# Rounding the last layer's weights earlier, and a last quarter worked group by group

## What was changed

The pack `ffn` is loaded ahead of W1. ScalarE sums the magnitudes after the first attention; TensorE totals both sizes after the first output projection, and VectorE makes the steps before the experts are chosen. POOL scales and clips both weights right after its work for the expert choice, and the third pass, the subtraction with the change to bf16, is ScalarE's (`whole`). The second attention shifts both groups before it normalises either, takes the values later and divides the last copies between two engines. The last quarter is worked group by group: root, maximum, reciprocal and unit have one column each, rows are kept in float32 with the rounding constant in them until after the transpose, and the copy out of PSUM subtracts it. Warming matmuls and the order of some fills are set anew.

```diff
@@ -311,34 +311,28 @@
-    def vector(self, dve, values_copied, sums_alone=False):
+    def vector(self, dve):
         copy = self.nc.vector.tensor_copy
-        self.shift(dve, 0)
-        self.normalise(dve, 0)
-        dve.wait_ge(values_copied, 1)
-        self.shift(dve, 1)
-        self.normalise(dve, 1)
+        for p in range(GROUPS):
+            self.shift(dve, p)
+        for p in range(GROUPS):
+            self.normalise(dve, p)
         self.copy_sums(dve, copy, 0, 1)
         self.copy_turned(dve, copy, 1, 1)
-        if not sums_alone:
-            self.copy_sums(dve, copy, 1, 1)
-    def scalar(self, act, copy_values, meanwhile=None, sums_alone=False):
+        self.copy_sums(dve, copy, 1, 1)
+    def scalar(self, act, copy_values):
         copy = self.nc.scalar.copy
         self.scalar_exp(act, 0)
+        self.scalar_exp(act, 1)
         copy_values()
         self.copy_turned(act, copy, 0, 0)
         self.copy_turned(act, copy, 0, 1)
-        self.scalar_exp(act, 1)
-        if meanwhile is not None:
-            meanwhile()
         self.copy_sums(act, copy, 0, 0)
         self.copy_turned(act, copy, 1, 0)
         self.copy_sums(act, copy, 1, 0)
-        if sums_alone:
-            self.copy_sums(act, copy, 1, 1)
...
                 in_turn("sums0")
                 in_turn("choice")
+                in_turn("ffn")
                 w1_in_turn(0)
                 in_turn("w2")
                 in_turn("experts")
                 w1_in_turn(1)
-                in_turn("ffn")
                 load(sp, "attention1")
...
+                def total_sizes(k, columns):
+                    pe.wait_ge(sums_cleared, 2)
+                    pe.wait_ge(w_measured, columns.stop)
+                    for c in range(columns.start, columns.stop):
+                        last = nc.tensor.matmul(ps[:, 0, k:k + 1], all_ones[:, :], w_sums[:, c:c + 1],
+                                                start=c == columns.start, stop=c == columns.stop - 1)
+                    last.then_inc(w_totalled, 1)
+                total_sizes(0, slice(0, 2))
+                total_sizes(1, slice(2, 3))
                 await_pack(pe, "choice")
-                stay_warm(7, 7)
+                stay_warm(6, 7)
                 for p in range(GROUPS):
                     norm1.tensor(pe, p)
                 stay_warm(2, 7)
...
                 await_pack(pe, "experts")
                 await_pack(pe, "w2")
-                stay_warm(1, 5)
                 fill(1)
                 biases(0)
+                stay_warm(1, 6)
                 fill(2)
                 second(0)
+                stay_warm(1, 6)
                 fill(3)
                 turn_weights(2)
                 second(1)
@@ -868,9 +874,9 @@
                 fill(FILLS, 1)
                 fill(FILLS + 1)
                 second(3)
+                fill(FILLS + 2)
+                biases(1)
                 second(4)
-                biases(1)
-                fill(FILLS + 2)
                 turn_shares()
...
-                total_sizes(0, slice(0, 2))
                 stay_warm(8, 5)
                 for p in range(GROUPS):
                     norm2.tensor(pe, p)
@@ -925,21 +921,20 @@
                 pe.wait_ge(k1_parts, 1)
                 nc.tensor.matmul(head_columns(4), held["fold"][:, :], k1_roped[:, :], start=True, stop=True).then_inc(
                     k1_folded, 1)
-                total_sizes(1, slice(2, 3))
-                stay_warm(1, 0)
+                stay_warm(3, 0)
                 pe.wait_ge(q1_ready, 1)
                 pe.wait_ge(k1_ready, 1)
                 attn1.scores(pe, 0)
                 pe.wait_ge(w_scaled, 6)
-                values(xnT2, held["wv1"], v1_done)
+                stay_warm(3, 7)
                 attn1.scores(pe, 1)
                 pe.wait_ge(attn1.shifted, 1)
-                stay_warm(5, attn1.BANK[0] + 3)
+                values(xnT2, held["wv1"], v1_done, bank=SECOND_VBANK)
+                stay_warm(7, 0)
...
                 attn1.turn(pe, 0)
-                stay_warm(2, attn1.sums_bank(0))
+                stay_warm(2, 2)
                 pe.wait_ge(v1_ready, 1)
                 attn1.weighted_sums(pe, 0)
-                stay_warm(4, 0)
                 attn1.turn(pe, 1)
...
-                stay_warm(18, 7)
-                for p in range(GROUPS):
+                pe.wait_ge(w_whole, 1)
+                for p in range(GROUPS):
+                    stay_warm((10, 5)[p], 3)
                     pe.wait_ge(x_quantised, p + 1)
                     for a in range(2):
-                        last = nc.tensor.transpose(bank_bf16(EC, 2 + p, 2 * GT)[:, a * GT:(a + 1) * GT],
-                                                   xq[:, p, a * EC:(a + 1) * EC], held["identb"][0:GT, 0:GT])
+                        last = nc.tensor.transpose(ps[0:EC, 3, (2 * p + a) * GT:(2 * p + a + 1) * GT],
+                                                   xq[:, p, a * EC:(a + 1) * EC], ident[0:GT, 0:GT])
                     last.then_inc(x_turned, 1)
-                pe.wait_ge(w_rounded, 3)
-                for p in range(GROUPS):
+                    stay_warm(1, 0)
                     pe.wait_ge(x_copied, p + 1)
                     for n in (1, 0):
                         for a in range(2):
                             last = nc.tensor.matmul(ps[0:GT, 4 + 2 * p + n, :], xqT[p][:, a * GT:(a + 1) * GT],
                                                     w_q[0][:, a, n * FF:(n + 1) * FF], start=a == 0, stop=a == 1)
                         last.then_inc(up_done, 1)
-                stay_warm(20, 3)
-                for p in range(GROUPS):
+                for p in range(GROUPS):
+                    stay_warm((19, 4)[p], 1)
                     pe.wait_ge(y_quantised, p + 1)
                     for a in range(4):
-                        last = nc.tensor.transpose(bank_bf16(128, 2 + p, 4 * GT)[:, a * GT:(a + 1) * GT],
-                                                   yq[:, p, a * 128:(a + 1) * 128], held["identb"][0:GT, 0:GT])
+                        last = nc.tensor.transpose(ps[:, 2 + p, a * GT:(a + 1) * GT],
+                                                   yq[:, p, a * 128:(a + 1) * 128], ident[0:GT, 0:GT])
                     last.then_inc(y_turned, 1)
-                    pe.wait_ge(w_rounded, 6)
+                    stay_warm(2, 4)
+                    pe.wait_ge(w_whole, 2)
                     pe.wait_ge(y_copied, p + 1)
...
+                def sizes(column, w, rounded):
+                    await_pack(act, "ffn")
+                    act.wait_ge(sums_cleared, 1)
+                    nc.scalar.activation(rounded, w, ACT.Abs,
+                                         accum_out=w_sums[0:w.shape[0], column:column + 1]).then_inc(w_measured, 1)
+                for a in range(2):
+                    sizes(a, held["w_in"][:, a, :], w_q[0][:, a, :])
+                sizes(2, held["w_out"].rearrange("p a n -> p (a n)"), w_q[1][:, :, :].rearrange("p a n -> p (a n)"))
...
+                def whole(k, w):
+                    act.wait_ge(w_rounded, 2 * k + 2)
+                    act.wait_ge(pads0, 2)
+                    nc.scalar.activation(w_q[k][:, :, :], w, ACT.Identity,
+                                         bias=minus_round[0:w.shape[0], 0:1]).then_inc(w_whole, 1)
...
-                for a in range(2):
-                    sizes(a, held["w_in"][:, a, :], w_q[0][:, a, :])
+                whole(0, held["w_in"])
...
-                sizes(2, held["w_out"].rearrange("p a n -> p (a n)"), w_q[1][:, :, :].rearrange("p a n -> p (a n)"))
+                whole(1, held["w_out"])
                 act.wait_ge(k1_folded, 1)
                 nc.scalar.copy(KT1[:, :], head_columns(4)).then_inc(k1_ready, 1)
                 preload(ACT.Exp, 3)
-                attn1.scalar(act, values1, sums_alone=True)
-                preload(ACT.Sqrt, 4)
-                for p in range(GROUPS):
...
+                def root_y(p):
+                    act.wait_ge(y_squared, p + 1)
+                    nc.scalar.activation(y_root[:, p:p + 1], y_ss[:, p:p + 1], ACT.Sqrt, bias=held["eps"][0:GT, 1:2],
+                                         scale=1.0 / FF).then_inc(y_rooted, 1)
+                root_x(0)
                 copy_x(0)
+                root_x(1)
+                preload(ACT.Silu, 5)
+                silu(0)
                 copy_x(1)
-                silu(0)
                 silu(1)
                 preload(ACT.Sqrt, 6)
-                squares(0)
-                squares(1)
-                act.wait_ge(y_squared, GROUPS)
-                nc.scalar.activation(y_root[:, :], y_ss[:, :], ACT.Sqrt, bias=held["eps"][0:GT, 1:2],
-                                     scale=1.0 / FF).then_inc(y_rooted, 1)
+                for p in range(GROUPS):
+                    squares(p)
+                    root_y(p)
                 for p in range(GROUPS):
                     act.wait_ge(y_turned, p + 1)
```

(119 more changed lines are left out.)

13 lines of the change are left out of this document (3 added, 10 removed).

## The program it belongs to

```python
def _L1_attn_ref(x, norm_scale, norm_bias, W_attn, b_attn, W_proj, b_proj, sinks, rezero):
    ...
    y = (y @ W_proj + b_proj) * rezero
    return y

def _L1_ffn_ref(x, w_in, g_in, w_out, g_out):
    def rmsnorm(x, g):
        return x * jax.lax.rsqrt(jnp.mean(x * x, axis=-1, keepdims=True) + EPS_NORM) * g

    def activation_quant(x):
        scale = 127.0 / jnp.maximum(jnp.max(jnp.abs(x), axis=-1, keepdims=True), EPS_Q)
        return jnp.clip(jnp.round(x * scale), -128, 127) / scale

    def weight_quant(w):
        scale = 1.0 / jnp.maximum(jnp.mean(jnp.abs(w)), EPS_Q)
        return jnp.clip(jnp.round(w * scale), -1, 1) / scale
    ...
    h = bitlinear(x, w_in, g_in)
    up, gate = jnp.split(h, 2, axis=-1)
    y = jax.nn.silu(gate) * up
    return bitlinear(y, w_out, g_out)
```

## Where the time went without the edit

| | |
|---|---|
| median of three runs | 117.15 us (116.72 to 117.59) |
| the profiled execution: its own time | 117.49 us |
| its span on the slowest core (core 6) | 115.7 us |
| spans of all cores | 112.0 to 115.7 us |
| mean granted TensorE clock by core | 0.959 to 0.979 |
| share of the span: TensorE matmul, VectorE, ScalarE, POOL | 87%, 60%, 49%, 28% |
| chain that ended last: PE, DVE, POOL, ACT, issue | 51%, 18%, 15%, 11%, 4% |
| warming matmuls on zeros, busy | 24.2 us |

### Profiler output for the unedited kernel

The page is one execution under the profiler, slowest core; times in us unless marked ns, Lnnn a source line. Parts: engine busy times, 40 slices in busy tenths (PEclk is TensorE's granted clock), DMA queues, the critical chain, the costliest instruction groups (busy, mean ns, idle before and its releaser), DMA issues.

```text
span 115.7 us, 3475 instructions; the slowest of 8 cores (112.0 to 115.7 us)
## 1 busy us (share of the span) xinstructions
PE 100.6 (87%) x1505; PEld 70.3 (61%) x1516; DVE 69.0 (60%) x167; ACT 57.3 (49%) x109; POOL 32.4 (28%) x52
## 2 busy tenths in 40 slices
PE   5999899989999998899999987996978888949831
PEld 2567499878964657577787756655875464424320
DVE  5000702567875599896398689264457742967981
ACT  5000430767104559656586799176063627459520
POOL 8001388000000058000400000003999996004000
PEclk9999999999999999855999999999999999999995
DMA  3883633729319097283000000000000000000001
GB/s 73 204 261 130 210 90 130 269 99 331 103 47 346 22 312 313 55 321 158 6 0 6 0 6 0 6 0 0 0 6 0 0 3 6 0 0 8 0 0 38
DMA packets 2490, 10.29 MB, mean 89 GB/s; under 512 B 537, under 2 KB 1066, under 8 KB 1834
## 3 DMA queue, kind: packets, MB, share of 16 engines
q1 hardware_dynamic: 2472, 10.06, 26.0%
q10 hardware_dynamic: 2, 0.00, 0.0%
HBM read 9.95 MB, written 0.11 MB: 87 GB/s over the span
## 4 chain that ended last, share of the span: by engine, by line
PE 51%; DVE 18%; POOL 15%; ACT 11%; issue 4%; DVEq 0%; POOLq 0%
PE banks L792 9%; PE banks L840 6%; PE banks L667 6%; POOL w_in_rounded L1436 5%; PE banks L595 5%; PE banks L704 4%; ACT hidden L1049 4%; POOL pack_ffn_f L1427 3%; POOL pack_ffn_f L1432 3%; PE banks L684 3%; POOL w_out_rounded L1436 2%; ACT L604 2%; PE banks L750 2%; PE banks L804 2%; DVE hidden L1212 2%
## 5 line engine op out<-in xcount | busy, mean ns | idle before, releaser
L595 PE MATMUL banks<-zeros 128*128 128x512 bf16 x92 | 24.2, 393 | 2.4 <-DVE zeros L1121 1.2
L1049 ACT ACTIVATE hidden<-banks 128x864 f32<-128x864 f32 (+1 forms) x22 | 18.2, 866 | 6.9 <-PE banks L792 6.3
L1212 DVE TENSOR_TENSOR hidden<-hidden,weights_by_expert 128x1728 f32<-128x1728 f32 x8 | 15.6, 1958 | 5.3 <-ACT hidden L1049 5.3
L595 PEld LDWEIGHTS banks<-zeros 128*128 128x128 bf16 x103 | 9.6, 101 | 10.8 <-DVE zeros L1121 1.2
L792 PE MATMUL banks<-z_by_head,w_by_row 17*128 17x144 f32 x256 | 13.0, 320 | 0.8 <-ACT hidden L1049 0.6
L604 ACT ACT_TABLE_LOAD x10 | 12.8, 1283 | 1.4 <-PEq L1628 1.3
L792 PEld LDWEIGHTS banks<-z_by_head,w_by_row 17*128 17x128 f32 x256 | 10.2, 199 | 4.1 <-ACT hidden L1049 2.6
L840 PE MATMUL banks<-hidden,pack_w_f 128*16 128x144 f32 x256 | 11.0, 316 | 0.6 <-DVE hidden L1205 0.6
L1427 POOL TENSOR_SCALAR pack_ffn_f<-pack_ffn_f,w_inverse 128x192 f32<-128x192 f32 (+1 forms) x6 | 3.8, 653 | 23.4 <-DVE w_units L1257 23.4
L138 ACT ACTIVATE ln_rstd<-ln_mean_var,pack_first_f 72x1 f32<-72x1 f32 x6 | 1.8, 292 | 15.7 <-DVE ln_mean_var L107 15.6
L103 DVE BATCH_NORM_STATS2 ln_stats<-banks 72x6 f32<-72x192 f32 x6 | 2.1, 356 | 12.2 <-PE banks L667 8.9
(11 more groups left out here) (180 smaller groups left out, 173.5 us busy)
## 6 DMA issues: line engine op xcount, KB each, us to landing
w_by_row<-in_w_half_dram SPq DMA_DIRECT2D x2, 1024.0 KB, 5.5
pack_ffn_f<-in_pack_ffn_f_dram SPq DMA_DIRECT2D x1, 1760.0 KB, 9.3
pack_attention_f<-in_pack_attention_f_dram SPq DMA_DIRECT2D x1, 1452.5 KB, 5.8
pack_w_f<-in_pack_w_f_dram SPq DMA_DIRECT2D x1, 1024.0 KB, 5.5
pack_sums_f<-in_pack_sums_f_dram SPq DMA_DIRECT2D x1, 656.0 KB, 4.5
pack_qkv_f<-in_pack_qkv_f_dram SPq DMA_DIRECT2D x1, 594.0 KB, 7.9
pack_choice_f<-in_pack_choice_f_dram SPq DMA_DIRECT2D x1, 512.0 KB, 3.2
x_and_tok_w<-in_emb_dram SPq DMA_DIRECT2D x1, 504.0 KB, 7.1
```

Of the source, the lines that this page charges most:

```text
L595: nc.tensor.matmul(ps[:, bank, :], zeros[:, 0:128], zeros[:, :], start=True, stop=True)
L1049: nc.scalar.activation(hidden[:, at:at + width].rearrange("p (b n) -> p b n", b=banks), ps[:, bank:bank + banks, 0:run], ACT.Gelu_apprx_ta ...
L1212: nc.vector.tensor_tensor(own, own, spread(wt[:, HH * h:HH * (h + 1), :], 2, 3), ALU.mult).then_inc(mult_done, 2)
```

## Measured

Change in run time: +11.3%.

| | before | changed kernel |
|---|---|---|
| median | 117.37 us (116.72 to 117.66, 4 runs) | 130.47 us (129.35 to 131.24, 4 runs) |
| ratio, 95% interval | | 1.113 (1.102 to 1.125) |
| profiled execution: spans of the cores | 112.0 to 115.7 us | 116.3 to 128.0 us |
| mean granted clock by core | 0.959 to 0.979 | 0.893 to 0.984 |
| VectorE's first multiplication of the loop starts, core 6 | 45.75 | 49.24 |

The kernel is 13 us slower. The last four rows are differences of start times in the two timelines of core 6, the slowest in both; they account for the growth of its span: 3.5 + 9.5 - 2.2 + 1.5 = 12.3 us (128.0 - 115.7).

What follows compares the result with a forecast made beforehand. POOL, not the attention beside it, was taken to bound the kernel between 80 and 97.5 us; 117.15 - 2.8 + 0.5 + 0.75 = 115.6, less 0.8 for the clock, gave 114.8 us, range 112.4 to 117.0.

Steps and rivals of the forecast that it cites:

- moving the rounding into the expert loop: Between 80 and 97.5 us: POOL rounds some 30 us earlier, so only the projections set the last quarter's start, 2.4 us off.
- a chance to win: Slowest core, 49 to 55 us: two warming matmuls may prevent half clock; up to 3 us back, 0.8 counted.
- a fall elsewhere: New gaps in the last quarter or loop drop the clock: 3 us more, 118.6; slower by over 1% given 0.10.
- The totals ahead of norm1: Between first output projection and norm1: both size totals take about 0.8 where one warming matmul goes, costing 0.5 us.
- The gain behind the loop: Up to the last quarter: 2.4 us from earlier rounding, 0.3 from one size total, 0.1 from attention order; 2.8 off.
- The last quarter grows: Last quarter, worked in staggered groups: it starts later and the last quantised row comes later by some 0.75 us.

## Afterwards

### Why the prediction was wrong

Forecast was 114.8 us, a gain of 2%; measured were 130.5, a loss of 11% (ratio 1.113, interval 1.102 to 1.125).

**The step that failed: moving the rounding into the expert loop was booked as free.** The forecast only asked what the move takes off the path between the second attention and the last quarter. It did not ask what works beside POOL at the new place: VectorE's multiplications of `hidden` by the expert weights, which have both inputs in SBUF. They blocked one another. The first two multiplications took 5.4 us instead of 2.0, TensorE waited 2.5 us for them, and its granted clock then stood at half (1.2 GHz) until as late as 77 us; from the first multiplication to the end of the loop core 6 took 39.0 us instead of 29.4. This is the main cause. The kernel before with nothing but twelve added POOL passes of those shapes, reading and writing a spare tile in the loop, took 125.4 us (ratio 1.061, interval 1.047 to 1.074) with the same 5.4 us; with the same passes as memsets, which read nothing, it took 117.9 us (1.000, 0.997 to 1.003). The changed kernel with the rounding held back until after the loop took 124.6 us, and its multiplications 2.0 us again. The Trainium skill, "SBUF — State Buffer", section "Who interferes with whom", states this pair: a VectorE instruction with two SBUF inputs contends with a POOL instruction that reads SBUF, and not with one that only writes it. The traces agree, 5.4 us against 2.0.

**The clock was taken as a chance to win, and it carried most of the loss.** The step held that two more warming matmuls might spare the 3 us that core 6 lost at half clock between 49 and 55 us, and counted 0.8 of them; a fall elsewhere was the rival, priced at 3 us. Two matmuls of 0.2 us on either side of a wait of 2.5 fill nothing of it. With twelve of them in that wait the changed kernel took 125.3 us although VectorE stayed blocked, and cores that kept the clock ran the loop in 29.6 us. With nothing blocked and the clock kept, the loop took 26.8 us when the rounding was held back. Blocking at full clock thus costs 2.8 us; the rest, up to 9.5 us on a core, is the clock.

**The earlier load was booked as free too:** the sum has no term for it. But with the load order alone changed the kernel took 119.6 us (ratio 1.021, 1.010 to 1.033). In the last microseconds of the load of 1760 KB, or just behind it, TensorE stops for up to 3.1 us in a row of small matmuls, on seven of eight cores, and on none in the kernel before (in two other kernels without the early load two cores stop, for 1.4 us at most). It waits for a block of instructions. In all 40 such stops of the eight traced kernels TensorE goes on 1.2 to 1.5 us after a block of 16 KB has landed on the queue that the profile calls `instruction`, and with the early load that block sets out at 23.8 to 27.8 us instead of 22.7 to 24.8. The Trainium skill, "Runtime: NRT & Kernel Launch", section "Instruction fetch mechanics", says that an engine's sequencer fetches the next block of instructions over a DMA queue of its own. The traces agree, by the 1.2 to 1.5 us of those 40 stops. That the load is what delays the block is likely by these times, and not shown. On core 6 of the changed kernel the loop begins 3.5 us later than before.

**The totals ahead of norm1** were priced at 0.5 us and cost nothing: from the end of the first projection to the first gelu of the loop both kernels take 9.86 us on core 6 (34.87 to 44.73, 38.36 to 48.22). The warming matmul that gave way was waiting time.

**The gain behind the loop was real, and smaller.** Forecast 2.8 us, measured 2.2 (22.3 to 20.1 us from the end of the loop to the last quarter, on every core to within 0.2). POOL's wait is gone; but the last quarter cannot start at the end of the projection as assumed, since VectorE copies the second group's sums first, a copy that the change moved to it from ScalarE, and is 1.0 us late (107.28 to 108.30). The move into the loop was not needed for this gain: with the rounding held back until after the loop, the same stretch took 20.1 us too.

**The last quarter grows by 1.5 us, forecast 0.75.** Up to the last quantised row the forecast was about right (0.6 us later, counted from the quarter's start). The missing 0.9 lie behind it. The chain of waits of core 6:

```profile
122.73 0.49 PE banks L973 x4
123.22 0.86 PE banks L589 x4
124.09 0.27 PE banks L966 x4
```

Four warming matmuls (L589) stand ahead of the second group's transposes (L966). The rows are ready at 123.27, the matmuls are done at 124.09: 0.8 us on the path to the end. The forecast had no term for this. It is read from the trace; no run left them out.

**What stays open.** With the rounding held back one core still lost its clock, from 48 to 72 us, after a stretch in which TensorE was busy 2.11 of 3 us; another core with 2.11 of 3 kept it. And in the changed kernel half clock lasts 3 us on one core and 24 on three others, although TensorE is busy 3.00 of 3 us in each full stretch of it. No run tells what decides either. The kernel before can lose its clock so too: in one of its 24 executions one core has a granted clock of 0.899 and a span of 124.0 us. And with memsets in place of the reading passes one core's loop took 33.2 us at half clock for 10 us, after a stop for a late block of instructions. So a blocked wait makes the long fall common, and is not its only way in. That is why undoing the main cause gave back 6 us on the metric and about 8 on the median of the core spans (122.7 to 115.0 us, where the kernel before has 114.0).

### What to carry to other kernels

Before moving work to an idle engine, list what its neighbours do there, instruction by instruction: here VectorE operations with two SBUF inputs and a POOL that reads SBUF blocked one another, while memsets did not. Then ask whether the work has to go there at all: put after the loop, it was still out of the way of the last quarter. Price a move by what it does to the engine that waits next, its clock included: 3.4 us of blocking became 9.5 us of loop. And a filler ahead of a wait is free only while the wait is longer than the filler.

### What the runs showed of the hardware

- Blocking shows as longer instructions, not as waits, and on both sides: a 128x864 pair of multiplications on VectorE 5.4 instead of 2.03 us, POOL's four 128x192 passes 7.00 instead of 1.63 us. The longest of these four took 2.33 us, about one 1.96 us multiplication of VectorE plus the pass's own 0.42.
- TensorE at half clock and busy 3.00 of 3 us in every stretch stayed there for 21 us (core 6 of the changed kernel, 55 to 76 us).
- A late block of instructions stops TensorE: 40 stops in eight kernels, all at the same matmul, each ended 1.2 to 1.5 us after a 16 KB block had landed on the `instruction` queue.
- A bulk load of 1760 KB and such stops go together, not exclusively: in the five kernels with the early load seven or all eight cores stop there, for up to 3.5 us; without it none of the kernel before, and two cores, for 1.4 us at most, of each of the two kernels with added POOL passes alone.
